# Two groups of 32x32-tile matmuls issued by turns on two diagonals of the TensorE array

**Profile.** How to read it: one execution, slowest core, us unless ns; L and a number is a source line. 1 busy time by engine, 2 the same in 40 slices (tenths; PEclk the granted TensorE clock), 3 DMA queues, 4 the chain that set the end, 5 groups by cost and what they waited for, 6 DMA issues and landing times.

```text
span 202.5 us, 8433 instructions; the slowest of 8 cores (198.5 to 202.5 us)
## 1 busy us (share of the span) xinstructions
PE 186.4 (92%) x3611; PEld 160.5 (79%) x3611; DVE 135.0 (67%) x417; ACT 104.3 (52%) x260; POOL 35.2 (17%) x71
## 2 busy tenths in 40 slices
PE   7869999999999998999999999999999999599960
PEld 2458898888898887789988788888899878399960
DVE  2655677787777988854685677655685888825552
ACT  3343567766755463675344446644236366349620
POOL 1022112332214320101130122111220102200011
PEclk9996999999999999999999999999999999969996
DMA  4961332162000000000000000000000000000011
GB/s 107 141 244 35 104 114 70 58 170 60 3 3 3 3 3 5 0 3 5 3 5 0 3 3 29 3 5 3 3 0 3 5 29 0 3 2 0 0 31 31
DMA packets 4839, 6.55 MB, mean 32 GB/s; under 512 B 576, under 2 KB 2752, under 8 KB 4800
## 3 DMA queue, kind: packets, MB, share of 16 engines
q1 hardware_dynamic: 4800, 5.98, 11.1%
HBM read 5.45 MB, written 0.52 MB: 30 GB/s over the span
## 4 chain that ended last, share of the span: by engine, by line
PE 74%; DVE 8%; ACT 5%; issue 5%; DMA 5%; SPq 1%; POOL 1%; POOLq 0%; DVEq 0%; ACTq 0%
PE ps L302 10%; PE ps L344 9%; PE ps L303 9%; PE ps L403 7%; PE ps L331 6%; PE ps L391 6%; PE ps L362 5%; PE ps L301 5%; DMA kkv<-w_qk 5%; PE ps L451 4%; PE ps L371 4%; PE ps L475 2%; PE ps L378 1%; PE ps L348 1%; PE ps L318 1%
## 5 line engine op out<-in xcount | busy, mean ns | idle before, releaser
L794 DVE TENSOR_TENSOR pm<-ps,table 128x512 f32<-128x512 f32 x32 | 22.1, 690 | 4.4 <-PE ps L403 3.7
L845 POOL TENSOR_TENSOR root<-ve,minus_half 128x2 f32<-128x2 f32 (+1 forms) x18 | 12.1, 670 | 68.8 <-DVE ve L691 45.0
L784 DVE TENSOR_TENSOR pds<-pds,table 128x128 f32<-128x128 f32 x32 | 9.5, 296 | 19.2 <-ACT pds L609 19.1
L801 DVE TENSOR_TENSOR wt<-ps,table 128x512 f32<-128x512 f32 x32 | 21.8, 681 | 0.0
L609 ACT ACTIVATE pds<-ps 128x320 f32<-128x320 f32 (+1 forms) x32 | 13.5, 421 | 16.1 <-PE ps L348 11.0
L344 PE MATMUL ps<-pm,kkv 128*32 128x128 f32 x512 | 21.1, 283 | 0.0
L866 POOL TENSOR_TENSOR kkv<-kkv,table 128x256 f32<-128x256 f32 x16 | 10.5, 654 | 51.6 <-ACT kkv L546 50.2
L546 ACT ACTIVATE kkv<-ps 128x512 f32<-128x512 f32 x16 | 9.5, 597 | 15.5 <-PE ps L303 15.5
L344 PEld LDWEIGHTS ps<-pm,kkv 128*32 128x32 f32 x512 | 12.3, 110 | 6.2 <-issue 5.8
L302 PE MATMUL ps<-gel_lo,wh_hi 128*128 128x256 f32 x64 | 15.9, 290 | 0.5 <-DVE xt_lo L724 0.5
L391 PE MATMUL ps<-qs,kt 32*128 32x128 f32 x256 | 16.1, 321 | 0.0
(11 more groups left out here) (124 smaller groups left out, 512.2 us busy)
## 6 DMA issues: line engine op xcount, KB each, us to landing
kkv<-w_qk SPq DMA_DIRECT2D x2, 256.0 KB, 6.5
kkv<-w_kv SPq DMA_DIRECT2D x2, 256.0 KB, 7.8
gel<-w SPq DMA_DIRECT2D x2, 256.0 KB, 9.3
pre<-h SPq DMA_DIRECT2D x2, 256.0 KB, 2.8
oe<-h SPq DMA_DIRECT2D x2, 256.0 KB, 3.1
x<-h SPq DMA_DIRECT2D x2, 256.0 KB, 2.6
out<-outt SPq DMA_DIRECT2D x4, 128.0 KB, 2.2
table<-tables SPq DMA_DIRECT2D x1, 384.0 KB, 10.0
```

What stands on the lines that cost most here:

```text
L794: tt(pm[:, n % 2], a_v, lower, ALU.mult).then_inc(s_m, 1)
L801: tt(wt[:, n % 2], w_v, lower, ALU.mult).then_inc(s_wt, 1)
L845: tt(root[:, i, cs], ve[:, i, cs], minus_half[:, cs], ALU.pow).then_inc(s_root[name], 1)
```

**Timings so far.**

| what | value |
|---|---|
| time, median of 3 (lowest to highest) | 203.49 us (202.67 to 204.13) |
| profiled execution, its own time | 204.41 us |
| profiled execution, span of its slowest core (3) | 202.5 us |
| spans of the 8 cores | 198.5 to 202.5 us |
| granted TensorE clock, mean of each core | 0.975 to 0.992 |
| PE (TensorE matmul) busy | 186.4 us, 92% of the span |
| PEld (weight load, overlaps PE) busy | 160.5 us, 79% |
| DVE (VectorE) busy | 135.0 us, 67% |
| ACT (ScalarE) busy | 104.3 us, 52% |
| POOL (GpSimd) busy | 35.2 us, 17% |
| TensorE waiting, longest single release | 2.0 us in all, L301 for DVE L732 |

**Task.**

```python
# attention: B=16, T=512, D=128, H=16 heads, DK=DV=32, GAMMA=0.99, a scan over t
def step(carry, qkv):
    S_K, C_QV, G = carry
    C_prev = GAMMA * C_QV
    k_C = einsum('bhk,bhkv->bhv', k_t, C_prev)
    G = GAMMA * G + k_t[..., :, None] * k_C[..., None, :]
    S_K = GAMMA * S_K + k_t[..., :, None] * k_t[..., None, :]
    C_QV = C_prev + q_t[..., :, None] * v_t[..., None, :]
    S_C = einsum('bhij,bhjv->bhiv', S_K, C_QV)
    o_t = einsum('bhk,bhkv->bhv', q_t, S_C - G)
    return (S_K, C_QV, G), o_t
# the outputs of all heads side by side (512 wide) @ Wo

x = x + layernorm(attention(layernorm(x)))
x = x + layernorm(ffn(layernorm(x)))
# ffn: silu(x@w1)*(x@w2) -> gelu(@h1) -> gelu(@h2) -> @w3, hidden width 512
```

**Modification.** The matmuls of `pd_state` (item `i1`, one slot back) and `outputs_state` (item `i3`, three slots back) were issued as two blocks: 8 calls for P and D, then 8 calls for O. Now each is cut into its two parts of 4 calls, and the parts go by turns: 4 of P/D, 4 of O, 4 of P/D, 4 of O. P and D stay on the tiles of rows h and columns h; O goes to the tiles of rows h and columns h+1 (mod 4), so that O stands 32 partitions further on in PSUM and in `oe`, and the rows of `attn_Wo` are rolled to fit. All waits of both groups (`s_pdc`, `s_s`, `s_oc`, `s_es`) now stand ahead of the first of the sixteen calls. The number and the shapes of the matmuls are what they were.

```diff
--- before.py
+++ after.py
@@ -318,18 +318,22 @@
                 nc.tensor.transpose(ot_v[:, 0:P], qs[:, u % 2, g, cols(cu)], ident)
                 nc.tensor.transpose(ot_v[:, P:2 * P], pds[:, n % 8, P:2 * P], ident).then_inc(s_t, 1)
 
-            def pd_state(n, u, j, g, c, cu):
+            def beside(h):
+
+                return rows((h + 1) % 4)
+
+            def pd_pair(n, u, j, g, c, cu):
 
                 pe.wait_ge(s_pdc, n)
                 if c == 1:
-                    pair = pds[:, (n - NG) % 8, 2 * P:]
-                else:
-                    pair = s_sum[:, g]
-                    pe.wait_ge(s_s, sums_up_to(n - NG))
-                for part in range(2):
-                    for h in range(4):
-                        mm(x_v[rows(h), cols(part)], pair[rows(h), part * DK:(part + 1) * DK], qs[rows(h), u % 2, g, cols(cu)],
-                           start=(part == 0), stop=False, skip_group_check=True)
+                    return pds[:, (n - NG) % 8, 2 * P:]
+                pe.wait_ge(s_s, sums_up_to(n - NG))
+                return s_sum[:, g]
+
+            def pd_state(pair, part, n, u, j, g, c, cu):
+                for h in range(4):
+                    mm(x_v[rows(h), cols(part)], pair[rows(h), part * DK:(part + 1) * DK], qs[rows(h), u % 2, g, cols(cu)],
+                       start=(part == 0), stop=False, skip_group_check=True)
 
             def pd(n, u, j, g, c, cu):
 
@@ -349,18 +353,19 @@
                                start=False, stop=True, skip_group_check=True)
                 m.then_inc(s_pd, 1)
 
-            def outputs_state(n, u, j, g, c, cu):
-                if n >= 1:
-                    pe.wait_ge(s_oc, n)
+            def outputs_pair(n, u, j, g, c, cu):
+
+                pe.wait_ge(s_oc, n)
                 if c == 1:
-                    pair = oe[:, u % 2, cu - 1, g, P:]
-                else:
-                    pair = e_sum[:, g]
-                    pe.wait_ge(s_es, sums_up_to(n - NG))
-                for part, src in ((0, pds[:, n % 8, 0:P]), (1, qs[:, u % 2, g, cols(cu)])):
-                    for h in range(4):
-                        mm(ot_v[rows(h), 2 * P:3 * P], pair[rows(h), part * DK:(part + 1) * DK], src[rows(h), :],
-                           start=(part == 0), stop=False, skip_group_check=True)
+                    return oe[:, u % 2, cu - 1, g, P:]
+                pe.wait_ge(s_es, sums_up_to(n - NG))
+                return e_sum[:, g]
+
+            def outputs_state(pair, part, n, u, j, g, c, cu):
+                src = qs[:, u % 2, g, cols(cu)] if part else pds[:, n % 8, 0:P]
+                for h in range(4):
+                    mm(ot_v[beside(h), 2 * P:3 * P], pair[rows(h), part * DK:(part + 1) * DK], src[rows(h), :],
+                       start=(part == 0), stop=False, skip_group_check=True)
 
             def outputs(n, u, j, g, c, cu):
                 b = u % 2
@@ -368,7 +373,7 @@
                     pe.wait_ge(s_oc, n)
                 pe.wait_ge(s_wt, n + 1)
                 for h in range(4):
-                    m = mm(ot_v[rows(h), 2 * P:3 * P], kkv[:, b, g, cu, 2, rows(h)], wt[:, n % 2, h, :],
+                    m = mm(ot_v[beside(h), 2 * P:3 * P], kkv[:, b, g, cu, 2, rows(h)], wt[:, n % 2, h, :],
                            start=(c == 0), stop=True, skip_group_check=True)
                 if c < NC - 1:
                     k = update_number(n)
@@ -481,10 +486,13 @@
                     i0, i1, i2, i3 = (item(slot, lag) for lag in range(LAG + 1))
                     if i2 and i2[4] < NC - 1:
                         turn_qd(*i2)
-                    if i1 and i1[4]:
-                        pd_state(*i1)
-                    if i3 and i3[4]:
-                        outputs_state(*i3)
+                    s_pair = pd_pair(*i1) if i1 and i1[4] else None
+                    e_pair = outputs_pair(*i3) if i3 and i3[4] else None
+                    for part in range(2):
+                        if s_pair is not None:
+                            pd_state(s_pair, part, *i1)
+                        if e_pair is not None:
+                            outputs_state(e_pair, part, *i3)
                     if i1:
                         pd(*i1)
                     if i3:
@@ -880,7 +888,7 @@
         "x": a["attn_x"].reshape(NCORES, U, NCU, P, D).transpose(0, 3, 1, 2, 4),
         "w_qk": np.stack([wq, wk], 2).reshape(D, 8 * P),
         "w_kv": np.stack([wk, wv], 2).reshape(D, 2 * 512),
-        "w_o": a["attn_Wo"],
+        "w_o": np.roll(a["attn_Wo"].reshape(NG, 4, DK, D), 1, 1).reshape(H * DK, D),
         "w_1": a["ffn_w1_w"].T, "w_2": a["ffn_w2_w"].T,
         "h_1": a["ffn_h1_w"].T.reshape(NM, P, HID).transpose(1, 0, 2).reshape(P, NM * HID),
         "h_2": a["ffn_h2_w"].T.reshape(NM, P, HID).transpose(1, 0, 2).reshape(P, NM * HID),
```

**Outcome.** Faster: a run takes 3.0% less time than it did.

The changed kernel takes 197.15 us (median of 4; 196.36 to 197.88) against 203.37 us (median of 4) for the kernel before: a ratio of 0.9695, 95% interval 0.966 to 0.9731, that is 5.5 to 6.9 us less. The profiled execution took 196.71 us (204.41 before), its slowest core 194.8 us (202.5 before), and the median core of either die is 6.4 and 6.5 us shorter (193.9 and 193.2 against 200.3 and 199.7).

The account below looks back on a forecast made before the run. The prediction took TensorE to bound the kernel, with 74% of the chain that ended last. At most 20 x 0.44 = 8.8 us, of which some 6.5 reach the end: 203.5 - 6.5 = 197.0 us, range 194.8 to 203.2.

Parts of the forecast that it names:

- Eight tiles at once, though they share rows and columns: In the P/D and O matmuls: four tiles share the time, four others could join, so eight run at once.
- 0.44 us a slot: Thirty-two records of P/D and O, 14.4 ns apart, take 0.46 us instead of 0.90, saving 0.44 us.
- Twenty slots: Both groups stand together in 10 slots of each of two sequences, 20 in all; at most 8.8 us.
- The share that reaches the end: Of at most 8.8 us, some 6.5 us reach the end, by TensorE's 74% of the chain.
- The number: Whole kernel: 6.5 us saved from 203.5, giving 197.0 us.
- The rival: Tiles sharing rows or columns do not overlap; waits add up to 0.1 us in 20 slots: 205.5 us; slower 0.06.

**Why the prediction was right, and where a step of it was off.**

The main cause of the outcome is that the second group of matmuls, the one for O, stands on four other 32x32 tiles of the array than the group for P and D, so that eight tiles work at once: from the first of the sixteen calls to the next group it takes 0.59 us instead of 1.00. With this placement and the earlier waits, and the calls in blocks as they were, the kernel took 198.55 us (0.9712 of the time before, 0.9641 to 0.9783); with the order by turns and the earlier waits alone, on the one diagonal, it took 1.0013 (0.9973 to 1.0054) of it. The change as a whole gives 0.9695 (0.966 to 0.9731): 197.15 us, where 197.0 was forecast.

**Eight tiles at once, though they share rows and columns: right.** The prediction read a start of a record every 28 ns and records some 110 ns apart on a tile as four tiles at work, and held that four more could join. In the changed kernel eight records start every 0.11 us. The Trainium skill, TensorEngine Tiling (Array Packing), Key Properties, says that different tiles can load weights and multiply in parallel; by that rule the second diagonal should come free, and the trace agrees: 1.00 us from the first record to the next group before, 0.59 us after.

**0.44 us a slot: close.** Measured are 0.41 us, as the distance from one of VectorE's masks of the scores to the next, one a slot (4.04 to 3.63 us). The prediction took 14.4 ns as the closest that starts can stand. That figure happened to fit (32 records in about 0.46 us), but it is no floor: two sets of four records that stand on different tiles start within 0.02 to 0.03 us of each other. What sets the pace in the trace is that each tile takes a new record every 0.11 us.

**Twenty slots: right.** The sixteen calls take 0.4 us less in the slots in which both groups stand, 7 to 16 and 23 to 32, and the distances fall in no other; three of the twenty give nothing to the whole.

**The share that reaches the end: the step that was mis-made.** The prediction multiplied 8.8 us by TensorE's 74% of the chain that ended last and got 6.5. No slot lost 26%. Seventeen slots became 0.41 us shorter (7.0 us; in one of them a stall hides it, see below), and three gave nothing. It looked for the loss in slots without projections and feed-forward work, where TensorE would wait for VectorE; it is in slots 13 to 15. For two of them the wait is on VectorE, which has work without a gap for 4.73 us between masks 12 and 13 in both kernels, a layer norm behind attention among it. Before, TensorE needed as long for the whole stretch, so that this cost nothing. With one of these layer norms left out, the stretch over the three slots fell by 0.81 us in the changed kernel (11.67 to 10.86) and not at all in the kernel before (11.68 and 11.69). The third is lost to ScalarE: between two matmul groups around slot 15 a chain of copies, with an activation table load of 1.28 us in it, and of the masks behind them took 5.09 to 5.10 us on all cores of all kernels, and TensorE waits at its end for 1.09 us where it waited for 0.69. That this chain holds the third saving is read from the traces; no run took the table load out.

**The number: in part luck.** 6.5 us were forecast and 6.2 came. The sum started 0.6 us too high (8.8, where 20 x 0.41 is 8.2), and the 2.3 us that it took off by a share of the chain stand for 1.2 us of three slots and some 0.8 us that are missing in one more.

**The rival: refuted.** It was that tiles on the same rows or columns do not overlap, and that the waits moved ahead cost up to 0.1 us a slot, 205.5 us. Both parts failed: the tiles overlap, and on one diagonal, with all the waits ahead, the slots took what they took before, but for one in which a stall of TensorE varies from core to core and from execution to execution.

**What stays open.** The seventeen slots make 7.0 us, the time fell by 6.2, with an interval of 5.5 to 6.9. In the profiled executions the slot from the mask of item 8 to that of item 9 took 4.36 us before and 4.75 us after (median of the cores), where 0.41 us less was due: that is 0.8 us. TensorE stands there in the middle of a group, with nothing that the profile shows to wait for. The same slot took 4.87 us with the order alone, 4.72 us in the kernel before with one layer norm left out, and 3.80 us in the changed kernel with it left out. So it varies with or without the change. On cores without the stall it takes 4.26 us with one diagonal and 3.67 us with two. The two slots behind mask 8 were on average 0.6 us longer than on such cores in the three kernels with one diagonal and 1.1 us in the three with two (24 cores each). This is a likely place for the missing tenths, but that was not shown.

**What to carry to other kernels.**

Two groups of small matmuls that do not depend on each other belong on disjoint tiles of the array, even where the tiles share rows and columns: it cost a shift of 32 partitions in the result, paid for by rolling the rows of a weight on the host, and gave 0.41 us of 1.00 each time, in 17 slots of 20. Look for groups whose records start four to a tile step while other tiles stand idle. Count the gain by slots, not by an engine's share of the chain: a slot gives all of it where that engine sets its length, and nothing where a chain over other engines does, whether one of them works without a gap or a single long instruction, as a table load, stands in its way.

**What the runs showed of the hardware.**

**Matmuls on another tile start ahead of earlier ones.** With sixteen records of P/D ahead of sixteen of O in the program, and the two groups on different tiles, P/D's first four started at 53.67 us, O's first four at 53.72 us and the last four of P/D at 54.02 us. The whole took 0.62 us, against 0.59 us when the program takes them by turns. The Trainium skill, TensorE: Matmul & The Clock Gate, The mechanism, holds that matmuls start strictly in program order and that only weight loads are pulled ahead; by that rule only the first of O's four steps could stand beside the last of P/D's, and the blocks would have saved one step, 0.11 us a slot, as I expected of that run. Here trace and page differ, and the measurement decides: the distances from mask to mask fell by 0.37 to 0.40 us a slot, and the kernel took 198.55 us against 203.84.

**A stall, and what followed it.** In the changed kernel, on core 5, TensorE stopped in the middle of the eight records of the scores, L396 (start us, us, then idle before and its cause in brackets):

```profile
44.63 0.48 PE L396 MATMUL ps<-qs,kt 32*128 32x128 f32 x3
46.78 0.38 PE L396 MATMUL ps<-qs,kt 32*128 32x128 f32 x3 [1.67 <-issue]
...
48.25 0.41 PE L303 MATMUL ps<-xt_hi,wqk_hi 128*128 128x256 f32 x1
48.46 0.41 PE L301 MATMUL ps<-xt_hi,wqk_lo 128*128 128x256 f32 x1
```

The same core by stretches (A:B, length, busy us of PE, PEld, DVE, ACT and POOL with their counts, then granted clock, DMA share, GB/s):

```profile
46.70:47.60 0.90, 0.81 (x21) 0.75 (x20) 0.00 (x0) 0.00 (x0) 0.00 (x0) 1.00 0.00 0
47.60:51.00 3.40, 3.40 (x52) 2.62 (x52) 2.31 (x4) 1.51 (x4) 0.00 (x0) 0.51 0.02 5
51.00:54.00 3.00, 3.00 (x88) 2.67 (x88) 1.62 (x4) 1.25 (x4) 0.75 (x2) 0.99 0.02 5
```

After 1.67 us without a matmul, and 0.9 us of work at the full granted clock, the clock stood at 0.51, the 1.2 GHz level, for 3.4 us, and the records of 256 columns followed each other every 0.21 us instead of every 0.11 to 0.12. This core lost about 2.1 us in the slot from mask 8 to 9 (5.80 against 3.67 us on the core without a stall) and 1.5 us more in the next (5.13 against 3.65). The kernel before has the same stall: 1.30 us on its core 1, in the same matmul group. The six traces hold 28 such stops of over 0.25 us in the two slots behind mask 8, all marked "issue". Each ends 1.3 to 1.6 us after a transfer of 16 KB of kind instruction on DMA queue 8 has ended; on this core that one ran from 44.40 to 45.32 us. By and large the slot was the longer, the later after mask 8 the transfer ended: on cores where it ended within 1.6 us no slot from mask 8 to 9 was more than 0.2 us long over the shortest, and where it ended over 2.4 us later all were by 0.7 us or more. So TensorE probably waits for its own instructions there. No run moved these transfers, so that this is a reading and not shown.
